# Three turns of a three-block decoder kernel get slot plans of their own, and its last batch other engines and banks

## The chip, the cores and the metric

The kernel runs on one core of a Trainium2 chip. A core has five engines with a queue each: TensorE (PE in the profile, PEld its weight loads), VectorE (DVE), ScalarE (ACT), GpSimd (POOL) and SyncE (SP), which here only issues DMAs. Each works its own instructions strictly in the order of the program and waits for the others by semaphores. The metric is the device time of one execution in microseconds; less is better.

## The reference

One decoder layer over x of 8 batches × 512 tokens × 256 features, 16 heads of 16. Cut to what matters:

```python
# 1: self-attention on amplitude and phase, causal
q_amp, k_amp = softplus(x @ Wq_amp.T), softplus(x @ Wk_amp.T)      # each normed by its head's rms
q_phi, k_phi = pi * tanh(x @ Wq_phi.T), pi * tanh(x @ Wk_phi.T)
scores = (q_amp*cos(q_phi)) @ (k_amp*cos(k_phi)) + (q_amp*sin(q_phi)) @ (k_amp*sin(k_phi))
x = layernorm(x + softmax(causal(scores * scale)) @ v @ Wo.T)
# 2: differential cross-attention on ctx, with a mask of 8 x 16 x 512 x 512 float32
attn = softmax(q1 @ k1 * SCALE + mask) - lam * softmax(q2 @ k2 * SCALE + mask)
out = attn @ v;  out = out / rms(out) * rms_scale * 0.2
x = layernorm(x + out @ W_o)
# 3: the 384 tokens of 512 with the highest score x @ w_router get gelu(x @ w_block); the others stay
x = layernorm(x + routed(x))
```

Every mask value has to be read (134 MB in all), since the kernel must know that it is zero; if it isn't, a slow path runs after the fast one.

## The kernel before

**Stages.** A batch passes four stages, one turn each: P projects amplitudes and phases and rotates them; A does self-attention, its norm and the projections of the cross-attention; X does the cross-attention and scans the mask; T does the rest (difference, rms norm, output projection, second norm, routing, feed-forward, third norm, store). Turn t works on batch t+2 in P, t+1 in A, t in X and t−1 in T, so the pipeline has 11 turns, t = −2 to 8. The first turn (−2) has only P of batch 0; the second (−1) has A of batch 0 and P of batch 1; turn 7 has X of batch 7 and T of batch 6; turn 8 has only T of batch 7.

**Order.** A turn is 64 slots. Tables of numbers (`SELF_START`, `K2_LATE`, `AMP` and so on, module constants) say in which slot each step stands, the same for all turns. Each engine has a function `body(turn)` that walks over the slots and writes down the steps of its own; so a table entry moves a step on every engine at once. In X every slot has one group of scores (`cross_group`), one `ex` activation of 128x1024 (`cross_exps`, L740), and every second slot the product with the values (`cross_values`, L1589). A quad is two heads, 8 slots. Its values gather in one PSUM bank, `psO[0]`; VectorE copies it out (`evacuate_cross`, L1030, in slot 8q+10), TensorE turns it back (`untranspose_cross`, slot 8q+11), and the next quad's first product, in the same slot 8q+11 and ahead of that, waits for the copy. Self-attention uses `psO[1]` in the same manner. All small products share two banks `psM`, in the order of the program.

**Mask.** It comes in 32 pieces of 512 KB per batch into two buffers (L468 on SP). VectorE scans a piece (`scan_mask`, L900) in the slots of `SCANS`; the load of the next but one piece waits for that scan. `send2` and `stack2`, which take split q and k of the cross-attention through a scratch in DRAM, stand in SP's queue between the mask loads.

**Self-attention's inputs.** P computes log parts on ScalarE (`log_part`, L760 to L764), softplus and squares on GpSimd (L585, L587), sums on VectorE (`sum_squares`, L963), the root `rs` on ScalarE, tanh and sines on ScalarE (`phases`), cosines on VectorE (L950, L952); GpSimd scales the amplitudes (L593) and multiplies with sines and cosines (`rotate`, L600, L602). `split_self` (L995 to L1006) splits one token block into two float16 terms, TensorE transposes it (`self_job`, L1448 with `stag`), VectorE copies queries (L927), ScalarE keys (L810). Half the heads are split early, half late, one turn on. In the first turn GpSimd also reorders the weights `w_q2` and `w_k2` (`order_weights`, L578), and VectorE and ScalarE prepare lambda.

**Norms.** Norms 2 and 3 are GpSimd's: the root (L628, L631) and the four blocks (L639); so are the squares ahead of the rms norm (L622) and the store (L644).

## Time and profile before

| | us |
|---|---|
| median of 3 runs | 1459.86 (1456.0 to 1460.28) |
| the profiled execution, own time | 1457.09 |
| its span, first to last instruction | 1455.5 |
| TensorE busy | 1186.8 (82%) |
| ScalarE busy | 898.8 (62%) |
| VectorE busy | 892.4 (61%) |
| GpSimd busy | 458.0 (31%) |
| mean granted TensorE clock | 0.944 of full speed |

The span is to be read by turns, since each is bound in its own way. The first self-attention group of the second turn starts at 59.7 us, the first cross-attention group of turn 0 at 157.6, and the `ex` activations of batch 7 run from 1285.2 to 1398.4. Turns 1 to 5 last about 166 us each. What comes after 1398.4 is the last batch alone.

### The profile page before, as it was taken

To read this page: it belongs to the slowest core of one execution; us is meant where nothing else is said; L and a number is where in the kernel's file an instruction comes from. 1 tells how busy PE (TensorE), PEld (TensorE's weight loads), DVE (VectorE), ACT (ScalarE), POOL (GpSimd) and SP (SyncE) were. 2 spreads that over 40 slices of the span, in tenths; PEclk is the share of its full clock that TensorE was granted. 3 is DMA by queue.
4 is the path that set the end of the run, shared out by engine and by line. 5 is a ranking of instruction groups with operands and counts; after the bars stand their busy time and mean duration, and the time that the engine had idled before them with its cause. 6 is when DMAs were issued, how large, how long until landed. Compare 5 with 4: busy or idle time off the path is not lost.

```text
span 1455.5 us, 21402 instructions
## 1 busy us (share of the span) xinstructions
PE 1186.8 (82%) x7586; PEld 498.7 (34%) x7586; DVE 892.4 (61%) x2346; ACT 898.8 (62%) x1011; POOL 458.0 (31%) x531
## 2 busy tenths in 40 slices
PE   5577789888998888988998888888898888977652
PEld 2334233324343343424333343424333243323121
DVE  3646455667567766667566765657567766455444
ACT  4443576685767757685667756676656857554540
POOL 4525112512253223612244222612244223002103
PEclk9698799999999999999999999999999999989986
DMA  4003475565747664574837655484746666776610
GB/s 161 10 1 71 137 176 153 129 191 131 183 127 164 170 152 121 133 202 119 195 114 161 172 149 144 116 217 118 170 123 138 188 135 187 181 201 163 201 64 17
DMA packets 104687, 206.86 MB, mean 142 GB/s; under 512 B 10368, under 2 KB 66048, under 8 KB 104576
## 3 DMA queue, kind: packets, MB, share of 16 engines
q1 hardware_dynamic: 103424, 201.24, 53.9%
q0 software_dynamic: 1152, 4.19, 0.7%
q8 instruction: 63, 1.03, 0.3%
q14 instruction: 48, 0.39, 0.1%
HBM read 184.43 MB, written 20.97 MB: 141 GB/s over the span
## 4 chain that ended last, share of the span: by engine, by line
PE 52%; DVE 22%; ACT 8%; issue 7%; DMA 5%; POOL 4%; SPq 0%; DVEq 0%; ACTq 0%; POOLq 0%
PE psM L1437 17%; PE psO L1589 10%; PE psM L1448 7%; PE psM L1506 7%; PE psS L1572 5%; PE psO L1554 3%; ACT ex L740 3%; DMA mask_t<-mask_dram 3%; PE psS L1539 3%; DVE mask_t L900 3%; POOL y L639 2%; ACT ex L732 2%; DVE stag L999 2%; DVE stag L1018 1%; DVE stag L995 1%
## 5 line engine op out<-in xcount | busy, mean ns | idle before, releaser
L740 ACT ACTIVATE ex<-psS 128x1024 f32<-128x1024 f32 x512 | 507.5, 1025 | 297.9 <-PE psS L1572 296.3
L1589 PE MATMUL psO<-ex,vals 128*17 128x512 f32 x2048 | 280.0, 619 | 29.3 <-DVE oT L1030 15.2
L613 POOL TENSOR_SCALAR_AFFINE_SELECT ex<-ex 128x256 f32<-128x256 f32 (+1 forms) x224 | 110.7, 509 | 516.6 <-ACT ex L732 516.5
L900 DVE SCALAR_TENSOR_TENSOR mask_t<-mask_t 128x512 f32<-128x512 f32 x256 | 181.9, 713 | 88.1 <-DMA mask_t<-mask_dram 87.8
L1572 PE MATMUL psS<-q_st,k_st 64*128 64x512 f16 x1024 | 197.5, 397 | 39.1 <-ACT ex L740 35.2
L732 ACT ACTIVATE ex<-psS 128x1024 f32<-128x1024 f32 x160 | 162.8, 1022 | 6.8 <-PE psS L1539 6.5
L1572 PEld LDWEIGHTS psS<-q_st,k_st 64*128 64x128 f16 x1024 | 46.3, 93 | 293.1 <-ACT ex L740 146.8
L1018 DVE CAST stag<-psM 128x512 f16<-128x512 f32 x64 | 44.2, 690 | 150.6 <-PE psM L1506 150.6
L1448 PE MATMUL psM<-ident,stag 128*128 128x128 f16 x1024 | 80.3, 231 | 67.9 <-DVE stag L1003 33.3
L1539 PE MATMUL psS<-q_st,k_st 128*128 128x384 f16 (+3 forms) x512 | 100.8, 312 | 24.4 <-ACT ex L732 16.1
L810 ACT ACTIVATE k_st<-psM 128x1024 f16<-128x1024 f16 x64 | 66.0, 1031 | 80.4 <-PE psM L1448 79.6
L1448 PEld LDWEIGHTS psM<-ident,stag 128*128 128x128 f16 x1024 | 64.2, 104 | 90.2 <-issue 46.7
L1554 PE MATMUL psO<-ex,vals 128*17 128x512 f32 (+3 forms) x1024 | 87.2, 436 | 2.0 <-POOL ex L613 1.5
L1448 PE MATMUL psM<-ident,oT 128*128 128x128 f32 x384 | 65.1, 298 | 26.9 <-DVE xT L1109 15.7
L639 POOL TENSOR_SCALAR y<-y,mv,rstd 128x256 f32<-128x256 f32 x64 | 83.0, 1308 | 1.7
L1048 DVE COPY o<-psM 128x272 f32<-128x272 f32 x64 | 28.2, 441 | 86.9 <-PE psM L1448 86.9
L628 POOL TENSOR_SCALAR rstd<-mv 128x4 f32<-128x4 f32 x24 | 8.1, 338 | 221.3 <-DVE mv L911 221.3
L1506 PE MATMUL psM<-xT,w_q 128*128 128x512 f32 x128 | 68.1, 657 | 11.1 <-DVE xT L1109 5.2
L1448 PEld LDWEIGHTS psM<-ident,oT 128*128 128x128 f32 x384 | 42.8, 147 | 93.1 <-issue 77.8
L585 POOL TENSOR_TENSOR work<-work 128x512 f32<-128x512 f32 x32 | 40.6, 1270 | 103.6 <-ACT work L764 102.0
L1437 PE MATMUL psM<-w_amp,xT 128*128 128x512 f32 x128 | 63.4, 619 | 7.8 <-DMA w_amp<-WkaT_dram 7.2
L1589 PEld LDWEIGHTS psO<-ex,vals 128*17 128x17 f32 x2048 | 35.0, 96 | 100.0 <-issue 82.6
(136 smaller groups left out, 1801.9 us busy)
## 6 DMA issues: line engine op xcount, KB each, us to landing
mask_t<-mask_dram SPq DMA_DIRECT2D x256, 512.0 KB, 4.8
scratch<-stag SPq DMA_DIRECT2D x64, 256.0 KB, 2.3
k_st<-scratch SPq DMA_DIRECT2D x128, 128.0 KB, 6.4
q_st<-scratch SPq DMA_DIRECT2D x128, 128.0 KB, 4.0
xT<-xT_dram SPq DMA_DIRECT2D x8, 512.0 KB, 7.5
x_tok<-x_dram SPq DMA_DIRECT2D x8, 512.0 KB, 6.0
ctxT<-ctxT_dram SPq DMA_DIRECT2D x8, 512.0 KB, 5.2
out_dram<-y POOLq DMA_DIRECT2D x8, 512.0 KB, 6.0
```

Source lines behind the costliest of these rows:

```text
L613: nc.gpsimd.affine_select(out=view, in_=view, compare_op=ALU.is_ge, fill=0.0, base=0, pattern=[[0, view.shape[1]], [1, P]], channel_multip ...
L639: nc.gpsimd.tensor_scalar(y[:, a, :], y[:, a, :], mv[:, n - 1, a, 0:1], rstd[:, n - 1, a:a + 1], ALU.subtract, ALU.mult).then_inc(sem[even ...
L732: nc.scalar.activation(ex1(g), pair(b, 1, g)[:, :], ACT.Exp, scale=1.0).then_inc(sem["exps1"], 1)
L740: nc.scalar.activation(ex2(g), pair(b, 2, g)[:, :], ACT.Exp, scale=DH ** -0.5).then_inc(sem["exps2"], 1)
L900: v.scalar_tensor_tensor(low, low, 0.0, high, ALU.not_equal, ALU.logical_or, accum_out=mask_bad[:, n:n + 1]).then_inc(sem["mask_seen"], 1)
L1437: i = mm(out, lhsT[:, c, :], w[:, c, w0:w0 + width], start=(c == 0), stop=(c == DC - 1))
L1448: i = nc.tensor.transpose(out[:, n * P:(n + 1) * P], src, identity)
L1506: i = mm(bank(b, use)[:, :], w[:, c, block_cols], srcT[:, c, :], start=(c == 0), stop=(c == DC - 1))
L1539: i = mm(pair(b, 1, n)[:, col:col + w], k1_st[:, h, kb * P:(kb + 1) * P], q1_st[:, h, kb * P:S], start=True, stop=True, skip_group_check=True)
L1554: i = mm(psO[1][32 * r:32 * r + VW, kb * P:S], vals1[:, kb, 4 * q + r, :], ex1(q * GROUPS1 + group)[:, col:col + w], start=(kb == 0), stop ...
L1572: i = mm(pair(b, 2, n)[:, j * BANK:(j + 1) * BANK], k_st[rows, h, kb * P:(kb + 1) * P], q_st[rows, h, :], start=True, stop=True)
L1589: ins = mm(psO[0][32 * stream:32 * stream + VW, :], vals2[:, kb, 2 * q + hh, :], ex2(2 * i + hh)[:, j * BANK:(j + 1) * BANK], start=(kb == ...
```

## The change

Three turns get their own tables, the last batch other banks and engines; the arithmetic stays as it is.

- The tables become fields of a class `Plan`; `STEADY` holds the numbers from before. `ALONE` is for turn −2, `FILL` for turn −1, one more for turn 7. Fields that are not named keep `STEADY`'s value.
- Turn −2: all amplitude blocks first, then all phases. For batch 0 VectorE multiplies with the cosines itself; `order_weights` goes to ScalarE; lambda is prepared in slot 62 of turn −1.
- Batch 7: odd quads of the cross-attention use `psO[1]` and `oT[:, 1]`; squares and both norms of T on VectorE, their roots on ScalarE; the first two token blocks are stored by SP, the others by GpSimd.

```diff
+STEADY = Plan()
+ALONE = Plan(AMP=each(0, 1), SUMS=each(4, 1), PHI=each(4, 1), V1=(8, 9), RS_AT=8, TRIG_AT=8, ROTATE_AT=9, COS_AT=10,
+             SPLIT1_EARLY={11: 0, 12: 1, 14: 2, 16: 3}, T1_EARLY={13: 0, 15: 1, 17: 2, 18: 3})
+FILL = Plan(SELF_START=(0, 5, 14, 19), SPLIT1_LATE={1: 0, 3: 1, 10: 2, 11: 3}, T1_LATE=each(10, 1), LOAD_X=0, LOAD_CTX=2,
+            K2_EARLY={15: 0, 17: 1}, V2_EARLY=20, PHI=each(14, 2), AMP={23: 0, 24: 1, 25: 2, 26: 3},
+            SUMS={25: 0, 26: 1, 27: 2, 28: 3}, ATT1_AT=28, WO1_AT=(29, 30), STATS1_AT=30, NORM1_AT=30, X1_AT=32, X1T_AT=33,
+            RS_AT=29, TRIG_AT=30, COS_AT=33, ROTATE_AT=32, Q2_EARLY={34: 0, 35: 1}, V1=(36, 37),
+            SPLIT1_EARLY=each(36, 2), T1_EARLY=each(38, 2))
+PLANS = {FIRST_TURN: ALONE, FIRST_TURN + 1: FILL}
+PLANS[B - 1] = Plan(K2_LATE={1: 0, 4: 1}, Q2_LATE={6: 0, 8: 1}, V2_LATE=10, MEAN_AT=9, RMS_AT=11, ATT2_AT=15, WO2_AT=(18, 20),
+                    STATS2_AT=20, NORM2_AT=21, ROUTE_AT=26, X2T_AT=28, SROW_AT=30, FFN_AT=32, GELU_AT=34,
+                    RANK_AT={32: (0,), 33: (1,), 34: (2,), 36: (3,)}, SELECT_AT=37, OUT_AT={38: (0,), 40: (1,), 41: (2,), 42: (3,)},
+                    STATS3_AT=44, NORM3_AT=46)
...
+        def cross_side(b, q):
+
+            return q % 2 if b.n == B - 1 else 0
...
+            def first_store(b):
+                wait(sp_, b, "out", 1)
+                sp_.dma_start(t["out"][b.at(1)].rearrange("(a p) d -> p a d", p=P)[:, 0:2, :], y[:, 0:2, :]).then_inc(out_first, 16)
...
+                if not b.exact and b.n == 0:
+                    return
                 wait(pool, b, "cos", a // 2)
                 nc.gpsimd.tensor_tensor(sn[:, a, :], sn[:, a, :], sp[:, a, :], ALU.mult).then_inc(sem["w_cos"], 1)
...
-                pool.dma_start(t["out"][b.at(1)].rearrange("(a p) d -> p a d", p=P), y[:]).then_inc(sem["out_st"], 16)
+                first = 2 if not b.exact and b.n == B - 1 else 0
+                pool.dma_start(t["out"][b.at(1)].rearrange("(a p) d -> p a d", p=P)[:, first:TB, :], y[:, first:TB, :]).then_inc(sem["out_st"], 16)
...
+            def last_rstd(b, n):
+                rsqrt(b, rstd[:, n - 1, :], mv[:, n - 1, :, 1], 1.0, LN_EPS, (f"aggr{n}", TB - 1), f"ln{n}_var", f"ln{n}_rstd")
...
+                    if not b.exact and b.n == 0:
+                        wait(dve, b, "cos", i)
+                        for a in range(TB)[h]:
+                            wait(dve, b, "amp_n", a)
+                            v.tensor_tensor(sn[:, a, :], sn[:, a, :], sp[:, a, :], ALU.mult).then_inc(sem["w_cos"], 1)
...
-                v.tensor_copy(oT[:, 0, :], psO[0][:, :]).then_inc(sem["oT2_sb"], 1)
+                v.tensor_copy(oT[:, cross_side(b, q), :], psO[cross_side(b, q)][:, :]).then_inc(sem["oT2_sb"], 1)
...
+            def last_squares(b):
+                wait(dve, b, "o2_diff", 0)
+                wait(dve, b.back(1), "out_st")
+                v.tensor_tensor(y[:], att2[:], att2[:], ALU.mult).then_inc(sem["o2_sq"], 1)
...
+            def last_normalise(b, n, event):
+                for a in range(TB):
+                    wait(dve, b, f"ln{n}_rstd")
+                    v.tensor_scalar(y[:, a, :], y[:, a, :], mv[:, n - 1, a, 0:1], rstd[:, n - 1, a:a + 1],
+                                    ALU.subtract, ALU.mult).then_inc(sem[event], 1)
...
-                    if q:
+                    if b.n == B - 1 and q == 1:
+                        wait(pe, b, "oT1_sb", QUADS1 - 1)
+                    elif b.n == B - 1 and q:
+                        wait(pe, b, "oT2_sb", q - 2)
+                    elif q:
                         wait(pe, b, "oT2_sb", q - 1)
```

In the order of instructions this shows at three places. **First turn, VectorE**, from the last amplitude block to the first split; `work<-psM` on L940 is the amplitude, on L944 the phase, L963 the sum, L969 the root, L958 the values. Before:

```order
L940 TENSOR_SCALAR work<-psM 128x512
L944 COPY work<-psM 128x512
L963 TENSOR_REDUCE ss<-work 128x32
L969 TENSOR_TENSOR rs<-rs,head_scale 128x4x16
L880 TENSOR_TENSOR ex<-ex 128x512
L882 TENSOR_REDUCE lam_sum<-ex 128x32
L958 COPY vals<-psM 128x32x16 x2
L950 TENSOR_TENSOR work<-work 128x1024
L952 TENSOR_SCALAR work<-work 128x1024
L950 TENSOR_TENSOR work<-work 128x1024
L952 TENSOR_SCALAR work<-work 128x1024
L995 CAST stag<-work 128x2x8x16 x2
```

And now, where L1022 is the phase, L1046 the sum, L1052 the root, L1041 the values, L1035 the new product with the cosine:

```order
L1022 COPY work<-psM 128x512
L1046 TENSOR_REDUCE ss<-work 128x32
L1041 COPY vals<-psM 128x32x16
L1052 TENSOR_TENSOR rs<-rs,head_scale 128x4x16
L1041 COPY vals<-psM 128x32x16
L1028 TENSOR_TENSOR work<-work 128x1024
L1030 TENSOR_SCALAR work<-work 128x1024
L1035 TENSOR_TENSOR work<-work 128x512 x2
L1028 TENSOR_TENSOR work<-work 128x1024
L1030 TENSOR_SCALAR work<-work 128x1024
L1035 TENSOR_TENSOR work<-work 128x512 x2
L1078 CAST stag<-work 128x2x8x16 x2
```

The last phase copy stands ahead of the last sum, a value copy ahead of the root; lambda is gone and four products came in. **Second turn, TensorE**, around the start of the third quad of self-attention (`psS<-q_st,k_st` of 128x512). Before:

```order
L1448 MATMUL psM<-ident,stag 128x128 x16
L1448 MATMUL psM<-ident,oT 128x128 x4
L1448 MATMUL psM<-ident,stag 128x128 x32
L1539 MATMUL psS<-q_st,k_st 128x512 x4
L1539 MATMUL psS<-q_st,k_st 128x384
L1539 MATMUL psS<-q_st,k_st 128x128
```

Now:

```order
L1547 MATMUL psM<-ident,stag 128x128 x32
L1547 MATMUL psM<-ident,oT 128x128 x4
L1640 MATMUL psS<-q_st,k_st 128x512 x2
L1536 MATMUL psM<-w_phi,xT 128x512 x2
L1640 MATMUL psS<-q_st,k_st 128x512 x2
L1607 MATMUL psM<-ctxT,w_k 128x512 x2
L1640 MATMUL psS<-q_st,k_st 128x384
L1640 MATMUL psS<-q_st,k_st 128x128
```

Phase and key projections, which stood further back, now stand between the score groups of quads 2 and 3. **Turn 7, VectorE**, slots 0 to 5; `mask_t` is a scan, `stag<-psM` the split of a key or query projection, `oT<-psO` the copy of a quad. Before:

```order
L900 SCALAR_TENSOR_TENSOR mask_t,mask_bad<-mask_t 128x512
L1030 COPY oT<-psO 128x512
L900 SCALAR_TENSOR_TENSOR mask_t,mask_bad<-mask_t 128x512
L1048 COPY o<-psM 128x4x68
L1070 RECIPROCAL work<-o 128x128
L1072 TENSOR_TENSOR work<-work,lam_w 128x128
L1054 TENSOR_SCALAR work<-o 128x128
L1056 SCALAR_TENSOR_TENSOR work,ok_n<-o,work 128x128
L1059 TENSOR_TENSOR ok_sum<-ok_sum,ok_n 128x1
L900 SCALAR_TENSOR_TENSOR mask_t,mask_bad<-mask_t 128x512
L1080 TENSOR_TENSOR o<-o,work 128x128x16
L1084 TENSOR_TENSOR att<-o 128x1024
```

Now:

```order
L978 SCALAR_TENSOR_TENSOR mask_t,mask_bad<-mask_t 128x512
L1101 CAST stag<-psM 128x512
L1103 TENSOR_TENSOR stag<-psM,stag 128x512
L1113 COPY oT<-psO 128x512
L978 SCALAR_TENSOR_TENSOR mask_t,mask_bad<-mask_t 128x512
L1131 COPY o<-psM 128x4x68
L1153 RECIPROCAL work<-o 128x128
L1155 TENSOR_TENSOR work<-work,lam_w 128x128
L1137 TENSOR_SCALAR work<-o 128x128
L1139 SCALAR_TENSOR_TENSOR work,ok_n<-o,work 128x128
L1142 TENSOR_TENSOR ok_sum<-ok_sum,ok_n 128x1
L1101 CAST stag<-psM 128x512
```

A split of a key projection stands ahead of the quad's copy, and a second one ahead of the third scan.

## Rows read from the trace of the kernel before

**Rows 1.** Busy time by stretch: stretch, length, each engine, PEclk, DMA share, GB/s
```profile
0.00:59.70 59.70, 28.14 (x113) 16.03 (x114) 34.18 (x66) 22.22 (x29) 31.85 (x39) 0.77 0.31 104
59.70:158.20 98.50, 74.71 (x452) 38.64 (x452) 51.04 (x125) 45.98 (x53) 37.67 (x50) 0.85 0.22 45
...
311.00:476.10 165.10, 143.98 (x948) 60.30 (x948) 109.95 (x289) 111.86 (x128) 57.28 (x64) 0.99 0.60 153
...
1285.20:1398.40 113.20, 85.00 (x498) 28.44 (x498) 58.98 (x164) 67.11 (x73) 16.72 (x14) 0.91 0.65 178
1398.40:1455.50 57.10, 16.90 (x66) 12.13 (x66) 26.04 (x82) 5.47 (x8) 15.71 (x14) 0.67 0.03 11
```

**Rows 2.** Timeline, first turn: start, length, engine, line, operation [idle before <-releaser]
```profile
24.57 0.68 DVE L944 COPY work<-psM 128x512 f32<-128x512 f32 x1
...
27.22 0.69 DVE L963 TENSOR_REDUCE ss<-work 128x32 f32<-128x512 f32 x1 [1.97 <-POOL work L587]
...
39.45 2.62 DVE L995 CAST stag<-work 128x256 f16<-128x256 f32 x2
...
55.19 0.48 DVE L995 CAST stag<-work 128x256 f16<-128x256 f32 x2
...
56.60 0.22 DVE L1006 COPY stag<-stag 128x256 f16<-128x256 f16 x1
...
59.69 1.86 PE L1539 MATMUL psS<-q_st,k_st 128*128 128x512 f16 x4 [1.21 <-ACT k_st L810]
```

**Rows 3.** Timeline, second turn
```profile
71.11 1.02 ACT L732 ACTIVATE ex<-psS 128x1024 f32<-128x1024 f32 x1 [0.72 <-PE psS L1539]
...
83.50 1.87 PE L1539 MATMUL psS<-q_st,k_st 128*128 128x512 f16 x4 [1.16 <-issue]
...
134.33 1.28 DVE L1109 COPY xT<-psM 128x512 f32<-128x512 f32 x2
...
135.66 3.78 PE L1506 MATMUL psM<-xT,w_q 128*128 128x512 f32 x4 [5.20 <-DVE xT L1109]
...
157.59 1.03 PE L1572 MATMUL psS<-q_st,k_st 64*128 64x512 f16 x4 [0.78 <-DMA q_st<-scratch]
```

**Rows 4.** Turn 7: who waited for whom (total, times, longest), then the timeline
```profile
ACT ex L740 <- PE psS L1572: 40.7, 19, 6.9
DVE mask_t L900 <- DMA mask_t<-mask_dram: 25.0, 14, 4.3
...
1327.04 1.02 ACT L740 ACTIVATE ex<-psS 128x1024 f32<-128x1024 f32 x1 [6.86 <-PE psS L1572]
...
1357.12 3.77 ACT L740 ACTIVATE ex<-psS 128x1024 f32<-128x1024 f32 x4 [1.08 <-PE psS L1572]
...
1372.30 0.69 DVE L900 SCALAR_TENSOR_TENSOR mask_t<-mask_t 128x512 f32<-128x512 f32 x1 [4.29 <-DMA mask_t<-mask_dram]
...
1396.68 0.69 DVE L900 SCALAR_TENSOR_TENSOR mask_t<-mask_t 128x512 f32<-128x512 f32 x1 [1.35 <-DMA mask_t<-mask_dram]
```

**Rows 5.** Timeline, turn 8 and one row of the second turn; last the landing of stores
```profile
122.41 1.38 DVE L917 TENSOR_SCALAR x_tok<-x_tok,mv,rstd 128x256 f32<-128x256 f32 x4 [0.94 <-POOL rstd L631]
...
1407.10 1.89 POOL L622 TENSOR_TENSOR y<-att 128x1024 f32<-128x1024 f32 x1 [38.45 <-DVE att L1084]
...
1410.27 0.26 ACT L722 ACTIVATE work<-work 128x64 f32<-128x64 f32 x1 [11.89 <-DVE work L1089]
...
1422.43 0.23 POOL L628 TENSOR_SCALAR rstd<-mv 128x4 f32<-128x4 f32 x1 [13.45 <-DVE mv L911]
...
1423.90 5.60 POOL L639 TENSOR_SCALAR y<-y,mv,rstd 128x256 f32<-128x256 f32 x4
...
1443.46 0.23 POOL L628 TENSOR_SCALAR rstd<-mv 128x4 f32<-128x4 f32 x1 [13.96 <-DVE mv L911]
...
1450.03 0.86 POOL L644 DMA_DIRECT2D out_dram<-y  x1 [0.30 <-POOL y L639]
...
DMA to landing us min/median/max: 3.5/6.0/7.2
```

More of the change, by code:

```diff
@@ L3 @@
 import itertools
+from dataclasses import dataclass, field
 import numpy as np
@@ L69 @@
[L69 to L92 removed]
+@dataclass
@@ L233, in __init__ @@
             for n in range(SLOTS):
-                for stage, use, events in slot_uses(n):
+                for stage, use, events in slot_uses(turn.at, n):
                     b = turn.stage(stage)
@@ L240, in __init__ @@
                         last[k % 2] = [(b, *e) for e in events]
-                for stage, use in slot_jobs(n):
+                for stage, use in slot_jobs(turn.at, n):
                     b = turn.stage(stage)
@@ L252, in __init__ @@
                     groups += [(turn.X, "exps2", n)]
-                if turn.A is not None and n in SELF_AT:
-                    self.group[turn.A.n, 1, SELF_AT[n]] = len(groups), (groups[-2] if len(groups) >= 2 else None)
-                    groups += [(turn.A, "exps1", SELF_AT[n])]
+                if turn.A is not None and n in turn.at.SELF_AT:
+                    self.group[turn.A.n, 1, turn.at.SELF_AT[n]] = len(groups), (groups[-2] if len(groups) >= 2 else None)
+                    groups += [(turn.A, "exps1", turn.at.SELF_AT[n])]
         self.total = len(self.use)
@@ new lines, in body @@
+                    if X is not None and n in at.Q2_LATE:
+                        split2(X, "q2", 1, at.Q2_LATE[n])
+                    if A is not None and n in at.K2_EARLY:
+                        split2(A, "k2", 0, at.K2_EARLY[n])
+                    if A is not None and n in at.Q2_EARLY:
+                        split2(A, "q2", 0, at.Q2_EARLY[n])
+                    if P_ is not None and n in at.AMP:
+                        amplitudes(P_, at.AMP[n])
+                    if P_ is not None and n in at.PHI:
+                        phase_arguments(P_, at.PHI[n])
@@ new lines, in body @@
+                    if A is not None and n in at.K2_EARLY:
+                        project2(A, "k2", 0, at.K2_EARLY[n])
+                    if A is not None and n in at.Q2_EARLY:
+                        project2(A, "q2", 0, at.Q2_EARLY[n])
+                    if A is not None and n == at.V2_EARLY:
+                        cross_attention_values(A, 0)
+                    if P_ is not None and n in at.AMP:
+                        amplitudes(P_, at.AMP[n])
+                    if P_ is not None and n in at.PHI:
+                        phases(P_, at.PHI[n])
@@ L1676, in body @@
+                    if P_ is not None and n in at.V1:
+                        self_attention_values(P_, at.V1.index(n))
+                    if A is not None and n == at.X1T_AT:
                         wait(pe, A, "x1", TB - 1)
```

518 lines of the change are left out of this document (275 added, 243 removed).

## The prediction

> **What bounds the kernel now.** I read the stretches of the span first [rows 1], since the diff touches only the two turns ahead of the steady state, turn 7 and the last batch. In a steady turn TensorE is busy 144 of 165 us at a clock of 0.99: nothing of the change is in there, and I leave turns 0 to 6 as they are. The other stretches are bound otherwise. In the first 59.7 us TensorE is busy 28 and waits for a chain over ScalarE, GpSimd and VectorE. In the second turn it is busy 75 of 98.5 at 0.85. In turn 7 it is busy 85 of 113.2, and ScalarE idles 41 us waiting for scores [rows 4]. In the last 57.1 us one step follows another, and no engine is busy for half of it. So I take the timeline for each of the four, then the waits for turn 7.
>
> **First turn.** (a) The root waits for the last sum, which ends at 27.9 [rows 2]. With amplitudes ahead of phases the last amplitude comes three matmul blocks earlier, but VectorE keeps order: the last phase copy now stands ahead of the last sum. That copy started at 24.57 as the last of eight blocks, the eight blocks are the same, so the sum ends at 24.57 + 0.68 + 0.69 = 25.9: 2.0 us earlier. A value copy of about 0.65 now stands ahead of the scaling of the root, which leaves 1.4. (b) Four products with cosines move to VectorE, at about 0.65 each by the reduction of the same 128x512 (0.69): the first split starts at 39.45 − 1.4 + 2.6 = 40.6. (c) In return GpSimd is done by then. In the trace the first split ran against its products and the ordering of weights: its two casts took 2.62 us, and those of the last split, with GpSimd quiet, 0.48 [rows 2]. A quiet split lasts 55.19 to 56.82, so 1.63. Four of them and four query copies of 0.69 are 9.3 us of VectorE, and splits now stand ahead of copies, so TensorE's transposes lie beside them; the last transposes and the key copy add about 2.1. The second turn's first group starts at 52.0 instead of 59.69: **7.7 us gained**. The ordering of weights on ScalarE (eight copies, about 0.4 each between 0.26 for 64 columns [rows 5] and 1.02 for 1024 from PSUM [rows 3]) lies between the sines and the first key copy, where ScalarE would be idle; uncovered it would cost 3.3. Bounds of this turn: a gain of 4, if the products on VectorE and GpSimd's meet fully, to 9, if the splits start no later than before.
>
> The row of 2.62 against 0.48 shows VectorE held up while GpSimd works. The Trainium skill says the same ("SBUF — State Buffer", on contention between engines): the port pair of the two is locked for a whole instruction, also by a VectorE product with two SBUF inputs against a reading GpSimd one. That speaks against the new products of (b). By the rule the first two of them could each wait out one GpSimd product, which would make the gain of this turn about 2.5 smaller.
>
> **Second turn.** From its first group to that of the third quad it took 83.50 − 59.69 = 23.8 us [rows 3]: ten activations until 72.1, then 11.4 us for four rounds of split, transposes and copies, one after another. Two of the four splits now stand in slots 1 and 3, where VectorE is idle. That takes 2 × (1.63 + 0.69) = 4.6 us off, and the denser order a little more: **4.8 gained**. From there to turn 0 it took 74.1 us. TensorE's work up to the last amplitude block is now gapless, but it has more ahead of that block (two key projections, one value projection). Behind it stands a chain that the plan does not shorten: log part, squares, sum, root, sines, cosines, copy of the transposed x1 (ending 135.6), then queries, splits, transposes until 157.6, 22 us. In it the query projection ran at the low clock of 1.2 GHz, 3.78 us for 4 matmuls after TensorE had idled 5.2 [rows 3]. The idle time ahead of it stays, so does the low clock. The two query projections and the values now come first and the four splits after them, where before one split stood between. I take **0.3 gained**, with bounds of 4 lost (all four splits behind, at the low clock) and 4 gained. The lambda chain in slot 62 stands on ScalarE ahead of turn 0's first activation: **0.2 lost**, at most 1.5.
>
> **Turn 7.** Two floors. TensorE: 85 us busy. Mask: where VectorE waits for each piece, the ten scans from 1372.30 to 1396.68 lie 2.71 us apart, so 32 pieces need 87 us, with the start 88. It took 113.2. The surplus of 25 comes from serial waits: turn 7's slots are short, so a chain of T spaced for long slots (rms norm, GpSimd's norm) catches TensorE waiting, in one case for 6.86 us of ScalarE [rows 4]; splits of the late key and query projections and the ranking hold the scans, and so the loads. The plan spreads T over 46 slots instead of 33 and puts the projections first. The second half (from 1357.12) took 41.3 us with 13 pieces, a surplus of 6 over the mask's pace although part of T stood in it; I give each half a surplus of 5: 98 us, **15 gained**. The second bank gives little by itself: TensorE may run the next quad's first product early, but right behind it stands the turning back of the old quad, which waits for the same copy; that is 1 us of work for each late copy. Four splits (1.4 each) now stand ahead of early scans and of the copy of batch 6's last quad, which puts the first six scans about 4 us later; after that loads go at the mask's pace. Bounds: 5 gained (those 4 us and the early slots' waits are not made up) to 25 (the floor).
>
> **Last batch alone.** Squares: GpSimd 1.89 against 1.22 for VectorE with the shorter hand-over, −0.75. Norm 2: 1422.43 to 1429.50 on GpSimd is 7.1; the new way is two activations of at most 0.26 and four blocks that took VectorE 1.38 in the second turn [rows 5], with hand-overs 2.05. Of the 5.0 I give back 0.6, since routing products lay between GpSimd's blocks and now stand behind all four: −4.4. Norm 3 and hand-over: 1443.46 to 1450.03 is 6.6, against 2.05: −4.5. The store landed 3.5 after its issue, the shortest of all; half of it may save 0.7 (0 to 1.3). Nothing hides this chain, so all of it counts: **10.4 gained** (9 to 11.5). The extra table loads that one may fear don't arise, the roots use the set that is loaded, and gelu's load still ends ahead of the feed-forward.
>
> **Sum.** 7.7 + 4.8 + 0.3 − 0.2 + 15 + 10.4 = 38.0. The profiled execution took 1457.1, 1.6 more than its span: 1419. The median of the runs lies 2.8 above it. Predicted: **1421**.
>
> **Rivals.**
> 1. Turn 7 stays bound by its order (chance 0.2). For it: VectorE keeps evacuations, scans and splits in one queue, and each quad's turning back waits for the copy behind all scans before it. Against it: the late half of the turn already ran close to the mask's pace. Turn 7 gains 5 and the sum is 28: 1431.
> 2. Turn 7 reaches the mask's floor (0.12). For it: TensorE's 85 us fit. Against it: both floors are within 3 us of each other, and two nearly full queues that wait for each other seldom meet both. It gains 25: 1411.
> 3. The front gives half (0.15): the second turn's chain from the last amplitude to the queries is no shorter and the splits fall behind, 4 lost there, the first turn gains 6.5. Then the front gives 7 instead of 12.6: 1427.
> 4. Slower than before (0.03). Place: SP's queue in the first ten slots of turn 7. Four sends wait for splits, four stackings for the sends' landing, and mask loads stand behind them. If each of the eight cost the ring a wait of its own of 6 to 7 us, up to the longest ones in rows 4, turn 7 would grow by 50. It decides from the point where turn 7 lasts over 113.2 + 23 + 4.4 = 141 us. At 163 us the whole is 1487. Against it: the same eight stood in the ring before, and VectorE waited 25 us in all for masks.
> 5. The change does not do what it says (0.01): the slot numbers move steps but waits keep them where they were; then 1457.
>
> The forecast itself has 0.49.
>
> **Range and chances.** All upper ends together are 16 + 25 + 11.5, which no single case reaches; all lower ones 3 + 5 + 9 = 17. With rivals 1 to 3 inside, 8 in 10 is 1408 to 1435. A measurement of this kernel tells about 0.3%, 4.4 us, from no change. Faster 0.95, within it 0.02, slower 0.03.
>
> **What would show it.** First self-attention group near 52 and two casts of the first split near 0.5 us; third quad 19 us later; turn 0's first scores near 145; turn 7's activations over 98 us, with scans 2.7 apart through most of the turn; from the last activation to the end 46.7; steady turns still 165 to 166. I am wrong if scans in turn 7 still have gaps over 4 us in its first half, if the query projections of the second turn start more than 52 us behind the third quad, or if a steady turn changes by more than 1 us.

## The result, and the profile after

| | before | after |
|---|---|---|
| median | 1457.93 (4 runs, 1455.23 to 1460.28) | 1437.27 (4 runs, 1430.56 to 1444.05) |
| the profiled execution | 1457.09 | 1435.03 |
| its span | 1455.5 | 1433.4 |

The ratio is 0.9866, with a 95% interval of 0.9817 to 0.9914: faster by 1.3%, 20.7 us between the medians and 22.1 between the profiled executions, where I had forecast 38. The time lies above my range. I go through the same stretches as before, between the same marks; a cut is always the start of an activation that opens a stretch.

| stretch | before | after | change | forecast |
|---|---|---|---|---|
| start to first self activation | 60.7 | 52.3 | −8.4 | −7.7 |
| to the third quad's | 23.8 | 19.5 | −4.3 | −4.8 |
| to turn 0's first | 73.7 | 75.7 | +2.0 | −0.1 |
| turns 0 to 6 | 1127.0 | 1126.1 | −0.9 | 0 |
| turn 7, first to last activation | 113.2 | 110.5 | −2.7 | −15 |
| from there to the end | 57.1 | 49.3 | −7.8 | −10.4 |

So three steps were mis-sized, turn 7 by 12.3 us, the end by 2.6, the second turn's later part by 2.1. The rows of the changed kernel that answer to [rows 1], with the same columns (stretch, length, each engine, PEclk, DMA share, GB/s); the first cut lies 0.35 us ahead of the first score group, which starts at 51.65:

```profile
0.00:51.30 51.30, 25.54 (x112) 14.48 (x112) 29.10 (x65) 24.12 (x36) 22.67 (x27) 0.87 0.35 121
51.30:147.00 95.70, 70.45 (x452) 37.73 (x452) 55.52 (x127) 45.99 (x54) 38.25 (x50) 0.88 0.23 50
298.20:465.20 167.00, 145.21 (x948) 60.76 (x948) 111.12 (x295) 111.83 (x127) 57.72 (x64) 0.98 0.59 155
1273.60:1384.10 110.50, 84.46 (x498) 27.96 (x498) 59.12 (x162) 67.47 (x74) 17.10 (x14) 0.88 0.64 181
1384.10:1433.40 49.30, 18.97 (x66) 13.46 (x66) 30.15 (x95) 6.30 (x13) 0.71 (x1) 0.67 0.04 12
```

Turn 7 does the same work in nearly the same time, at 181 GB/s as against 178. Its waits (total, times, longest), to be read beside [rows 4]:

```profile
ACT ex L809 <- PE psS L1673: 38.9, 25, 12.0
DVE mask_t L978 <- DMA mask_t<-mask_dram: 36.0, 15, 5.3
...
PE psM L1547 <- DVE oT L1113: 15.6, 3, 10.4
```

ScalarE waits 38.9 us for scores instead of 40.7, and a single wait of 12.0 is new. VectorE waits 36.0 for masks instead of 25.0. The timeline of the changed kernel follows that one wait back, first ScalarE, then TensorE, then VectorE (a scan is `mask_t<-mask_t`, the copy of a quad `oT<-psO`):

```profile
1322.67 1.02 ACT L809 ACTIVATE ex<-psS 128x1024 f32<-128x1024 f32 x1 [12.04 <-PE psS L1673]
```

```profile
1320.97 1.12 PE L1547 MATMUL psM<-ident,oT 128*128 128x128 f32 x4 [10.43 <-DVE oT L1113]
```

```profile
1309.37 0.69 DVE L978 SCALAR_TENSOR_TENSOR mask_t<-mask_t 128x512 f32<-128x512 f32 x1 [5.26 <-DMA mask_t<-mask_dram]
...
1315.08 0.69 DVE L978 SCALAR_TENSOR_TENSOR mask_t<-mask_t 128x512 f32<-128x512 f32 x1 [5.02 <-DMA mask_t<-mask_dram]
...
1316.29 0.69 DVE L978 SCALAR_TENSOR_TENSOR mask_t<-mask_t 128x512 f32<-128x512 f32 x1 [0.51 <-DMA mask_t<-mask_dram]
...
1319.62 0.69 DVE L978 SCALAR_TENSOR_TENSOR mask_t<-mask_t 128x512 f32<-128x512 f32 x1 [2.63 <-DMA mask_t<-mask_dram]
...
1320.23 0.69 DVE L1113 COPY oT<-psO 128x512 f32<-128x512 f32 x1
```

The copy of the quad could go nearly 10 us earlier, when the last product (1309.50 to 1310.55) is done, but the last three of these scans still stand ahead of it in VectorE's order, and each waits for its mask. The masks are late because of SyncE's queue, here the whole of it over 20 us (`SPq`: start and time of issue):

```profile
1290.01 1.80 SPq L555 DMA_DIRECT2D k_st<-scratch  x4
1291.90 0.38 SPq L541 DMA_DIRECT2D scratch<-stag  x1
1292.33 0.47 SPq L531 DMA_DIRECT2D mask_t<-mask_dram  x1
1300.76 1.74 SPq L555 DMA_DIRECT2D q_st<-scratch  x4
1302.89 0.38 SPq L541 DMA_DIRECT2D scratch<-stag  x1
1303.33 0.46 SPq L531 DMA_DIRECT2D mask_t<-mask_dram  x1
1308.19 1.73 SPq L555 DMA_DIRECT2D q_st<-scratch  x4
1309.97 13.56 SPq L531 DMA_DIRECT2D mask_t<-mask_dram  x6
```

The third send (L541) goes out at 1291.90 and lands 8.8 us later; the stacking (L555) waits for it until 1300.76, and so does the mask load behind it, which goes out at 1303.33 although its buffer had been scanned and free since 1297.3. In the kernel before, the four sends of this turn landed in 2.1 to 3.2 us and stood 11 to 21 us apart.

In the second turn VectorE's norm and GpSimd's scaling of the next batch now start together. The changed kernel, to be read beside the 1.38 us of the same norm in [rows 5]:

```profile
114.18 4.25 POOL L648 TENSOR_TENSOR work<-work,rs 128x512 f32<-128x512 f32 x4
114.22 4.35 DVE L995 TENSOR_SCALAR x_tok<-x_tok,mv,rstd 128x256 f32<-128x256 f32 x4 [1.50 <-POOL rstd L688]
```

Four blocks take 4.35 us, three more than before, and the query projections start 54.4 us behind the third quad instead of 52.2. At the end, the matmuls of the last batch, beside a root and four blocks of a norm as they now are:

```profile
1399.79 6.06 PE L1536 MATMUL psM<-w_o,att_T 128*128 128x256 f32 x16 [0.69 <-ACT att_T L872]
...
1413.98 5.78 PE L1536 MATMUL psM<-w_ffn,att_T 128*128 128x256 f32 x16
```

```profile
1425.28 0.21 ACT L791 ACTIVATE rstd<-mv 128x4 f32<-128x4 f32 x1 [3.58 <-DVE mv L989]
1425.52 0.20 ACT L793 ACTIVATE rstd<-rstd 128x4 f32<-128x4 f32 x1
1425.76 1.38 DVE L1213 TENSOR_SCALAR y<-y,mv,rstd 128x256 f32<-128x256 f32 x4 [0.51 <-ACT rstd L793]
1426.52 0.39 SPq L522 DMA_DIRECT2D out_dram<-y  x1
...
1427.44 0.71 POOL L702 DMA_DIRECT2D out_dram<-y  x1 [53.01 <-DVE y L1213]
```

### The profile page after: what moved, and what is told of

The parts are those of the page before. It is cut to its first block, busy times and chain, and to the rows that moved or that the text cites. A ratio compares the mean times of both kernels' runs of the same rounds, so it can differ in the third digit from the quotient of the medians.

```text
span 1433.4 us, 21413 instructions
## 1 busy us (share of the span) xinstructions
PE 1180.5 (82%) x7586; PEld 496.5 (35%) x7586; DVE 896.7 (63%) x2359; ACT 902.1 (63%) x1023; POOL 437.2 (31%) x506
## 3 DMA queue, kind: packets, MB, share of 16 engines
q8 instruction: 62, 1.02, 0.3%
## 4 chain that ended last, share of the span: by engine, by line
PE 54%; DVE 22%; ACT 8%; issue 7%; DMA 5%; POOL 3%; SPq 1%; DVEq 0%; ACTq 0%
PE psM L1536 18%; PE psO L1694 11%; PE psM L1547 7%; PE psM L1607 6%; PE psS L1673 5%; PE psO L1655 4%; ACT ex L809 3%; PE psS L1640 3%; DMA mask_t<-mask_dram 3%; ACT ex L801 2%; DVE mask_t L978 2%; POOL y L696 2%; DMA scratch<-stag 2%; DVE stag L1082 2%; DVE work L1028 1%
## 5 line engine op out<-in xcount | busy, mean ns | idle before, releaser
L1547 PE MATMUL psM<-ident,stag 128*128 128x128 f16 x1024 | 76.2, 225 | 60.5 <-DVE stag L1086 25.2
L1640 PE MATMUL psS<-q_st,k_st 128*128 128x384 f16 (+3 forms) x512 | 97.9, 305 | 24.5 <-ACT ex L801 16.6
L1547 PEld LDWEIGHTS psM<-ident,stag 128*128 128x128 f16 x1024 | 60.8, 100 | 80.3 <-issue 47.1
L696 POOL TENSOR_SCALAR y<-y,mv,rstd 128x256 f32<-128x256 f32 x56 | 72.9, 1312 | 1.5
L1536 PE MATMUL psM<-w_o,att_T 128*128 128x256 f32 x256 | 67.2, 409 | 2.7 <-ACT att_T L872 1.4
```

The source lines that it names most:

```text
L696: nc.gpsimd.tensor_scalar(y[:, a, :], y[:, a, :], mv[:, n - 1, a, 0:1], rstd[:, n - 1, a:a + 1], ALU.subtract, ALU.mult).then_inc(sem[even ...
L1536: i = mm(out, lhsT[:, c, :], w[:, c, w0:w0 + width], start=(c == 0), stop=(c == DC - 1))
L1547: i = nc.tensor.transpose(out[:, n * P:(n + 1) * P], src, identity)
L1640: i = mm(pair(b, 1, n)[:, col:col + w], k1_st[:, h, kb * P:(kb + 1) * P], q1_st[:, h, kb * P:S], start=True, stop=True, skip_group_check=True)
```

## The experiments

Each kernel below is the changed kernel with one edit or a few. The stretches are read apart, so one profile answers for several places. No edit touches turns 0 to 6; they took 1125.0 to 1129.1 us in all profiles but that of the even scans, where they took 1133.6 (its execution, 1439.4, was the slowest of five, the other four lay at 1432.2 to 1433.2). In the table, "slots 0–10" and "10–20" are the parts of turn 7 up to its activations of slots 10 and 20, ratios are to the kernel before.

| | 3rd quad to turn 0 | turn 7 | slots 0–10 | 10–20 | tail | median | ratio (95%) |
|---|---|---|---|---|---|---|---|
| before | 73.7 | 113.2 | 16.9 | 27.9 | 57.1 | | |
| after | 75.7 | 110.5 | 18.3 | 30.8 | 49.3 | 1437.3 | 0.9866 (0.9817–0.9914) |
| turn 7 steady | 75.2 | 110.6 | 18.5 | 27.0 | 47.5 | 1435.2 | 0.9852 (0.9831–0.9872) |
| sends on GpSimd | 78.1 | 104.4 | 18.3 | 22.9 | 48.7 | 1433.6 | 0.9839 (0.9811–0.9867) |
| T spread only | 75.3 | 105.2 | 13.1 | 22.5 | 47.7 | 1430.8 | 0.9823 (0.9802–0.9844) |
| even scans | 76.6 | 104.2 | 18.2 | 20.7 | 49.7 | 1432.8 | 0.9833 (0.9813–0.9854) |
| three places | 73.6 | 111.7 | 18.3 | 31.6 | 48.2 | 1437.1 | 0.9862 (0.9841–0.9883) |
| busy TensorE | 80.2 | 108.0 | 18.3 | 28.5 | 50.8 | 1440.2 | 0.9887 (0.9865–0.9909) |
| T spread, even scans | 75.2 | 101.7 | 13.9 | 17.6 | 48.4 | 1427.8 | 0.9800 (0.9780–0.9821) |
| half the mask | 76.7 | 105.6 | 18.3 | 27.1 | 49.8 | 1431.8 | 0.9813 (0.9789–0.9836) |
| together | 76.0 | 101.7 | 13.1 | 18.5 | 47.2 | 1426.7 | 0.9788 (0.9755–0.9821) |
| together, sends on GpSimd | 73.1 | 113.1 | 14.0 | 20.6 | 47.0 | 1439.5 | 0.9871 (0.9833–0.9909) |
| weights on GpSimd | 75.2 | 110.3 | 18.2 | 30.3 | 48.2 | 1438.4 | 0.9870 (0.9842–0.9898) |
| second turn steady | 73.2 | 110.1 | 18.2 | 29.6 | 48.5 | 1436.7 | 0.9859 (0.9835–0.9882) |

Four profiles have turn 7 exactly as in the changed kernel (it, busy TensorE, and the last two rows): 108.0 to 110.5. A difference under some 2.5 us in that column is no finding. What the expectations call "the first twelve slots" is the time up to the scan of slot 12, the eighth: 26.0 before, 35.8 after. The activation of slot 12 itself starts 23.4 us into the turn before and 27.2 after.

### Turn 7: which part of its plan gives, and which takes

**Turn 7 back on the steady tables.**

```diff
-PLANS[B - 1] = Plan(K2_LATE={1: 0, 4: 1}, Q2_LATE={6: 0, 8: 1}, V2_LATE=10, MEAN_AT=9, RMS_AT=11, ATT2_AT=15, WO2_AT=(18, 20),
...
+PLANS[B - 1] = Plan()
```

> The changed kernel with turn 7 back on the steady tables; its front, its two banks and its end stay. Turn 7 (first to last activation) took 113.2 us before and 110.5 in the changed kernel. Theory A: the plan of turn 7 has two parts that cancel, T spread out (worth about 10) and the four late projections packed into slots 1 to 10, whose sends and stackings hold the mask loads in SP's queue (costs about 8). Then turn 7 is back at 112 to 114 and its first twelve slots take 26 us (before 26.0, changed 35.8). Theory B: the 2.7 us are those of the second bank, and the plan gives nothing: turn 7 stays at 110 to 111. The rest of the kernel: within 1 us of the changed one.

110.6: the plan as a whole gives nothing, which is what theory B says. But the next run shows that it is a sum of two parts.

**T spread, projections where they were.**

```diff
-PLANS[B - 1] = Plan(K2_LATE={1: 0, 4: 1}, Q2_LATE={6: 0, 8: 1}, V2_LATE=10, MEAN_AT=9, RMS_AT=11, ATT2_AT=15, WO2_AT=(18, 20),
+PLANS[B - 1] = Plan(MEAN_AT=9, RMS_AT=11, ATT2_AT=15, WO2_AT=(18, 20),
```

> The changed kernel with the late key, query and value projections of turn 7 back in their steady slots (6, 16, 20, 24 and 9); only T is spread. Theory A: sends stand 4 to 10 slots apart again, the loads are not held, first twelve slots 26 to 28 us, turn 7 at 101 to 105. Theory C (mask's pace): 108 to 111. Theory B (spreading T gives nothing, waits are elsewhere): 112 to 114.

105.2, and the eighth scan comes at 26.4, as theory A has it. The two runs differ only in where T stands: spreading it gives 5.4. This run and the changed kernel differ only in where the projections stand: packing them costs 5.3. Theory A's two parts that cancel are there, each about half of what I put for the first and two thirds of the second.

**Sends and stackings of turn 7 on GpSimd**, written into its function `body`, while SyncE leaves them out.

```diff
+                    if X is not None and X.n == B - 1:
+                        if n - 2 in at.K2_LATE:
+                            stack2(pool, X, "k2", 1, at.K2_LATE[n - 2])
...
+                        if n in at.K2_LATE:
+                            send2(pool, X, "k2", 1, at.K2_LATE[n])
```

> The changed kernel, but in turn 7 the four sends and the 16 stacking DMAs of batch 7's second half are issued by GpSimd's queue instead of SP's, in the same slots, with semaphores of their own; SP then holds only mask loads there. Theory A (SP's queue, that is, mask loads stand behind the stackings' waits for the sends to land): the first twelve slots take 26 to 29 us instead of 35.8, the stall of 12 us at slot 20 is gone, turn 7 takes 100 to 104. Theory C (the scans of the first half simply want masks faster than the DMA engines bring them, 16 pieces in 28 slots): still about 35 for the first twelve slots, turn 7 at 109 to 111. Against both: a DMA issued by GpSimd took 0.7 to 0.9 us of issue each, so its last stacking could be late for slot 32; that would show as a stall at slot 32.

104.4, just above theory A's range, with the eighth scan at 28.6, inside it. The gain is all in slots 10 to 20: 22.9 instead of 30.8. The first ten slots stay at 18.3, against 13.1 in the run before with the projections late: that is the projections' own work. The sends land no faster there (4.2 to 8.0 us), so what had cost was not their slowness but that loads stood behind it. The longest wait of each kind, after this edit:

```profile
ACT ex L824 <- PE psS L1690: 33.0, 26, 4.5
...
DVE mask_t L993 <- DMA mask_t<-mask_dram: 24.3, 16, 4.6
```

**Scans in every second slot.**

```diff
-PLANS[B - 1] = Plan(K2_LATE={1: 0, 4: 1}, Q2_LATE={6: 0, 8: 1}, V2_LATE=10, MEAN_AT=9, RMS_AT=11, ATT2_AT=15, WO2_AT=(18, 20),
+PLANS[B - 1] = Plan(SCANS=tuple(range(0, 64, 2)), K2_LATE={1: 0, 4: 1}, Q2_LATE={6: 0, 8: 1}, V2_LATE=10, MEAN_AT=9, RMS_AT=11, ATT2_AT=15, WO2_AT=(18, 20),
```

> The changed kernel with the 32 scans of turn 7 in every second slot (0, 2, ... 62) instead of crowded into its first half. Theory A (SP's queue): the loads are held as before, since the eight sends and stackings stand in the same slots, but fewer scans stand there, so 3 to 5 us less: 105 to 107. Theory C (the first half's scans want masks faster than they come): the first twelve slots take 24 to 27 us, turn 7 at 98 to 102. Evenly, a scan is due each 3.4 us at 110 us a turn, against the 2.7 us that a piece took where VectorE waited for each.

104.2: between A (105 to 107) and C (98 to 102), nearer to A. My reading, not tested by itself: with fewer scans among the first twenty slots fewer are there to wait, and fewer stand ahead of a quad's copy.

**Half of each piece of the last mask.**

```diff
-                sp_.dma_start(mask_t[:, n % 2, :], rows[:, (n % 2) * 2 * S:(n % 2 + 1) * 2 * S]
+                width = S if b.n == B - 1 else 2 * S
+                sp_.dma_start(mask_t[:, n % 2, 0:width], rows[:, (n % 2) * 2 * S:(n % 2) * 2 * S + width]
```

> The changed kernel with only half of each piece of batch 7's mask loaded (30 pieces of 256 KB instead of 512 in turn 7; half of that batch's mask is not read), same number of DMAs, waits and scans. If turn 7 waits for bytes (C), VectorE's waits for masks go and the first twelve slots take 25 us: turn 7 at 100 to 103. If it waits for the place of the loads in SP's queue (A), the send at slot 4 may still land faster than in 8.8 us, since less is in flight, but the loads still stand behind it: 105 to 108. If neither, 110.

105.6, as A expected. Half the bytes at 111 GB/s, and slots 10 to 20 still take 27.1, with a wait of 10.8 at the same place. The third send still took 7.0 us to land, and the eighth scan came at 32.7, where theory C had about 25. So bytes are not the main thing that the first half lacks; some 5 us of the turn hang on them.

```profile
1277.70:1383.30 105.60, 82.13 (x498) 27.37 (x498) 58.95 (x164) 67.41 (x74) 17.19 (x14) 0.92 0.44 111
```

**T spread and even scans, projections steady.**

```diff
-PLANS[B - 1] = Plan(K2_LATE={1: 0, 4: 1}, Q2_LATE={6: 0, 8: 1}, V2_LATE=10, MEAN_AT=9, RMS_AT=11, ATT2_AT=15, WO2_AT=(18, 20),
+PLANS[B - 1] = Plan(SCANS=tuple(range(0, 64, 2)), MEAN_AT=9, RMS_AT=11, ATT2_AT=15, WO2_AT=(18, 20),
```

> Turn 7 with T spread, the projections of batch 7 in their steady slots and the scans in every second slot, on the changed kernel. Each of three cures alone took 5 to 6 us off turn 7 (104.4 sends on GpSimd, 105.2 projections steady, 104.2 scans even). Theory A': they all loosen the same knot, mask loads late in the first twenty slots; then two together give little more than one: 102 to 104. Theory A'': they loosen different ones (loads held in SP's queue; more masks asked for than come) and add: 97 to 100, the time forecast for the plan.

101.7, just under the range of A' (102 to 104), so the cures mostly loosen the same knot. It is the shortest turn 7 of all; the run with everything together repeats it. The longest wait left is one of 6.8 ahead of slot 29, where routing scores and a quad's copy out of `psM` stand behind a scan in VectorE's queue: the scan at 1322.06 waited 4.15 us for its mask, and TensorE 4.60 for the copy behind it.

```profile
1322.06 0.69 DVE L978 SCALAR_TENSOR_TENSOR mask_t<-mask_t 128x512 f32<-128x512 f32 x1 [4.15 <-DMA mask_t<-mask_dram]
...
1324.64 0.44 DVE L1131 COPY o<-psM 128x272 f32<-128x272 f32 x1
```

```profile
1325.13 1.12 PE L1547 MATMUL psM<-ident,y 128*128 128x128 f32 x4 [4.60 <-DVE o L1131]
```

### Second bank, second turn's norm, last store

**Three places at once.**

```diff
-            return q % 2 if b.n == B - 1 else 0
+            return 0
...
+                        if P_.n == 1:
+                            wait(pool, A, "x1", TB - 1)
                         scale_amplitudes(P_)
...
-                        first_store(T)
...
-                first = 2 if not b.exact and b.n == B - 1 else 0
+                first = 0
```

> The changed kernel with three changes in places that are read apart. (1) Second turn: GpSimd's scaling of batch 1's amplitudes waits for VectorE's four blocks of norm 1, which in the changed kernel took 4.35 us beside it and 1.38 before. If they hold each other up, the norm takes 1.4 again, the query projections start 2 to 3 us earlier and turn 0 starts 1 to 3 us earlier after the third quad (75.7 in the changed kernel); if the norm is slow for another cause, it stays at 4.3 and all is later by the wait. (2) Turn 7: batch 7's quads all use one bank again. With the plan and two banks turn 7 took 110.5, with the steady tables and two banks 110.6, with those and one bank 113.2. If the bank was worth 2.6 by itself, 112 to 114; if the plan's slots cover it, 110 to 111. (3) End: the last store undivided, by GpSimd. It was costed at 0.7 gained by the halves: then the tail is 0.7 longer; if the landing is not what the end waits for, the same within 0.3, apart from the clock of TensorE there.

(1) The norm takes 1.38 again and the stretch 73.6, 2.1 less, although GpSimd now starts 1.1 us later and needs 6.9 us for its four blocks:

```profile
113.85 1.38 DVE L994 TENSOR_SCALAR x_tok<-x_tok,mv,rstd 128x256 f32<-128x256 f32 x4 [1.50 <-POOL rstd L686]
...
115.31 6.89 POOL L646 TENSOR_TENSOR work<-work,rs 128x512 f32<-128x512 f32 x4 [1.50 <-DVE x_tok L994]
```

(2) With one bank turn 7 takes 111.7, 1.2 to 3.7 above the four profiles with two. Before and the run on steady tables, alike but for the bank there, stand 2.6 apart. Both differences point the same way, but they are about as large as what is no finding; the worth of the bank stays open between 0 and 3. (3) From the last block of the norm to the end it is 6.3 us with halves and 6.4 undivided, and in the other profiles with halves 5.7 to 6.5. The halves land sooner (2.6 us after the last issue, not 3.6), but no gain of the end is to be seen.

**The second turn on the steady tables.**

```diff
-PLANS = {FIRST_TURN: ALONE, FIRST_TURN + 1: FILL}
+PLANS = {FIRST_TURN: ALONE}
```

> The changed kernel with the second turn back on the steady tables; the first keeps its own. It shows what the plan of the second turn gives from the third quad to turn 0, where I forecast 0.3 gained (0.1 with lambda) and 2.0 were lost. Theory: the loss is VectorE's norm 1 beside GpSimd's scaling (4.35 us instead of 1.38); with the steady tables the norm takes 1.4, the third quad comes 23.5 to 24 after the first group and turn 0 73.5 to 74.5 after that. Then the whole plan of this turn gave 4.3 − 2.0 = 2.3, and turn 0 starts at 149.5 to 150.5. Rival: the norm is slow there too, the loss is another: turn 0 75.5 or more after the third quad.

Third quad 24.9 after the first activation (expected 23.5 to 24), turn 0 73.2 after that, the norm at 1.38: the scaling starts only behind it there. The plan of this turn gives 5.4 and loses 2.5.

```profile
115.78 1.38 DVE L995 TENSOR_SCALAR x_tok<-x_tok,mv,rstd 128x256 f32<-128x256 f32 x4 [0.93 <-POOL rstd L688]
117.37 4.11 POOL L648 TENSOR_TENSOR work<-work,rs 128x512 f32<-128x512 f32 x4 [1.63 <-DVE rs L1052]
```

**The ordering of weights back on GpSimd**, out of ScalarE's `body` and into GpSimd's, behind `rotate`.

```diff
-                        if P_.n == 0:
-                            order_weights()
...
+                        if P_.n == 0:
+                            order_weights()
```

> The changed kernel with the ordering of the two weights (eight copies) back on GpSimd, behind its products, in the first turn. It tests the step that VectorE's splits were slow because GpSimd worked beside them: the first split's two casts took 2.62 us before, and would take over 2 again (0.5 in the changed kernel), and the first group of the second turn starts at 55 to 57 instead of 52.3. Rival: GpSimd's products slowed them, not its copies of weights: then the casts stay near 0.5, and the group at 52 to 53. From there on: within 1 us of the changed kernel, if the weights are in order by then.

Neither: the first split's casts take 0.88 instead of 0.49, and the first activation comes 1.4 later, at 53.7. The last sum starts within 0.04 us of the changed kernel's, so the delay arises behind it: the first split starts 0.7 later, the second 1.3. The copies of weights (6.2 us here, ending at 43.0) slow only what still runs beside them. The 2.62 us before were GpSimd's products alone, which now end ahead of the split; the ordering of the weights started only at 47.21 there, when the first split's casts (39.45 to 42.07) were long done:

```profile
47.21 1.53 POOL L578 COPY w_q<-ex 128x256 f32<-128x256 f32 x4
```

The same place with the weights on GpSimd again:

```profile
41.88 0.88 DVE L1078 CAST stag<-work 128x256 f16<-128x256 f32 x2
...
44.02 0.48 DVE L1078 CAST stag<-work 128x256 f16<-128x256 f32 x2
```

### TensorE's clock, and all of it together

**Useless matmuls in TensorE's waits**, 19 and 7 in turn 8, 15 and 8 in the second turn; the first place stands for the four.

```diff
+TAIL, HEAD = (19, 7), (15, 8)
...
+            def fill(k):
+                for i in range(k):
+                    mm(psS[i % 2][:, 0:BANK], ident[:], w_amp[:, 0, :], start=True, stop=True)
...
+                        if T.n == B - 1:
+                            fill(TAIL[0])
                         wait(pe, T, "att2")
```

> The changed kernel with matmuls of no use (128x512 float32, about 0.47 each at full clock, into the score banks) where TensorE otherwise waits: 19 and 7 in turn 8, ahead of the transposes of the rms norm and of x2, and 15 and 8 in the second turn, ahead of the transposes of x1 and of the query projections. They cost at most their overrun, about 1 us in each place. Theory: in the changed kernel the granted clock fell to 0.5 in these waits and what came then ran at 1.2 GHz: output projection 6.06, feed-forward 5.78, two groups of eight transposes 1.97 each. If it stays at 2.4 GHz they take 3.5, 3.5 and 1.05 each: 5 to 7 us less in the tail (49.3 to 42 to 44), and 2 to 4 us less ahead of turn 0. Rival: the clock falls for another cause than idle time, or the waits only grow by what the work shrinks: tail 49 or longer.

The theory on the clock holds for the last batch: from the last activation to the feed-forward it was granted 1.00, output projection 3.72 instead of 6.06, feed-forward 3.69 instead of 5.78. But one such matmul takes 0.87 us, not 0.47, and 19 of them 16.5, so they overran the waits, and the rival's tail of 49 or longer came: both stretches grew, to 80.2 and 50.8. The medians, 1440.2 and 1437.3, are too close to call this kernel slower than the changed one.

```profile
1388.83 16.47 PE L1717 MATMUL psS<-w_amp,ident 128*128 128x512 f32 x38
...
1406.92 3.72 PE L1539 MATMUL psM<-w_o,att_T 128*128 128x256 f32 x16 [0.74 <-ACT att_T L875]
```

**Together.** T spread, even scans, the scaling behind the norm, and 11, 4, 5 and 4 matmuls.

> What helped in its place, together, on the changed kernel: in turn 7 T spread, projections of batch 7 in their steady slots, scans in every second slot (alone 101.7 us for the turn); GpSimd's scaling after VectorE's norm 1 in the second turn (alone 73.6 from the third quad to turn 0); and the useless matmuls in half the number, since one took 0.87 us and not 0.47: 11 and 4 in turn 8, 5 and 4 in the second turn. If TensorE's clock is what the end lacks, the tail falls from 48 to 49 to 43 to 44 (two groups of transposes 0.9 less each, output projection and feed-forward 2.1 to 2.3 less each), and the stretch from the third quad to turn 0 to 69 to 71. Sum against the changed kernel's 1435.0 of the profile: 9 + 5 + 5 = 19 less, 1414 to 1419. Rival: the matmuls delay the chain as much as they speed it, 1425.

1426.7, where I had expected 1414 to 1419: the rival's 1425 came. By its ratio it is faster than the changed kernel by about 0.8% (the two intervals just touch), but no better than the run with T spread and even scans alone, whose median is 1427.8. Turn 7 repeats at 101.7. The stretch ahead of turn 0 took 76.0, not 69 to 71. The tail is 47.2, not 43 to 44, and one less than without. The output projection shrinks to 3.72, but the feed-forward, which ran at the low clock again behind four matmuls and a wait of 1.5, to 5.38 only. In the next run it took 3.69, and the tail was 47.0. Of the 1.7 only 0.5 arrive, since VectorE ranks the tokens beside the feed-forward, and where that is faster the ranking ends last: from its start to the first store it is 12.1 us in one run and 11.6 in the other.

**Together, with sends and stackings on GpSimd.** The edit of the second run on top.

> The same as the run with all of it together, and the four sends and 16 stackings of turn 7 on GpSimd's queue as well. Theory A'' (each loosens a knot of its own): turn 7 at 98 to 100 instead of 101.7. Theory: with sends 4 to 10 slots apart, none stands ahead of a load for long and the queue no longer matters: 101 to 103, or 1 to 2 longer, since GpSimd's norm of batch 6 stands behind the waits. Everything else equal to the other within 1 us.

113.1, where neither theory went above 105: what cured turn 7 with the projections early harms it with the projections in their steady slots. GpSimd's queue holds batch 6's second norm; the third send had landed 46.5 us into the turn, but its stacking went out at 50.6, behind the norm, and ScalarE waited 9.9 us at slot 32 for the last of the queries.

```profile
1315.68 0.73 POOL L509 DMA_DIRECT2D scratch<-stag  x1 [5.12 <-DVE stag L1123]
...
1319.49 5.51 POOL L705 TENSOR_SCALAR y<-y,mv,rstd 128x256 f32<-128x256 f32 x4
1324.95 2.20 POOL L527 DMA_DIRECT2D q_st<-scratch  x4
1327.15 0.74 POOL L509 DMA_DIRECT2D scratch<-stag  x1
1332.24 2.13 POOL L527 DMA_DIRECT2D q_st<-scratch  x4 [4.36 <-DMA scratch<-stag]
```

## Why the prediction was right and wrong

- **First turn: right** (8.4 against 7.7). The sum ended earlier than forecast, the first split started at 41.17 (forecast 40.6), its casts took 0.49, the first score group came at 51.65 (52.0). That is 8.0 by the score group; the other 0.4 up to the activation is clock, its four matmuls in 1.02 us and not 1.86. In the other profiles with this front the activation came at 51.9 to 54.3. That VectorE's new products would meet GpSimd's was right as well: the first two took 2.24 us, the last two, with GpSimd quiet, 1.29. The step "GpSimd is done by then" carried the gain; of it the weights' move to ScalarE is 1.4, by the run that undoes it. One reading behind it was wrong: the first split did not run against the ordering of weights, only against the products.
- **Second turn to the third quad: right** (4.3 against 4.8); undone, the stretch is 5.4 longer.
- **Second turn, the rest: wrong**, +2.0 where I had −0.1. The step that failed is "the plan does not shorten" this chain, so nothing happens to it: I priced splits and idle time, and not that the root now comes early enough for GpSimd's scaling to start together with VectorE's norm. It did, and the norm took 4.35 instead of 1.38. Two runs show it, one that holds the scaling back and one that leaves the second turn as it was. The Trainium skill ("SBUF — State Buffer", on contention between engines) says that VectorE and GpSimd lock their shared port pair for a whole instruction. The trace agrees for VectorE: each of its blocks, 0.41 us undisturbed, now lasts 1.14 to 1.16 and ends 0.15 behind one of GpSimd's. GpSimd hardly lost by it, 4.25 us for its four against 4.11 in the run with the second turn on the steady tables. I had used that rule on the first turn only.
- **Turn 7: wrong**, 2.7 gained where I had 15. The step that failed is that the four splits, ahead of early scans, put "the first six scans about 4 us later; after that loads go at the mask's pace". The third to fifth scan came 4.4 us later, as said, the sixth 7.5. After that loads did not go at the mask's pace: they stood behind stackings that waited 2 to 9 us each for a send. I had named that very place in rival 4 and dismissed it with "the same eight stood in the ring before"; there the sends stood 11 us or more apart, here 6 to 11. The price was neither 0 nor 50 but 5 to 8: 5.3 by putting the projections back, 6.1 by moving the sends to another queue, 7.9 of it in slots 10 to 20. And the spreading of T, for which I took 15 net, is worth 5.4 by itself. "I give each half a surplus of 5" took the pace of VectorE's waiting scans for a pace that the whole turn can keep; the best turn 7 here, 101.7, still has 30.7 us of waits for masks in it. Rival 1, "turn 7 stays bound by its order" with a gain of 5, is the case that came, and what it gave for it, each quad's turning back behind the copy behind all scans, is the 12 us wait of the rows above. It deserved more than 0.2. Of my signs of being wrong two came: the sixth scan started 5.8 us behind the fifth, the eighth 7.5 behind the seventh, and the query projections of the second turn started 54.4 us behind the third quad.
- **Last batch: right in its large terms**, 7.8 against 10.4. Squares gave 0.7, norm 2 4.6 with the routing products behind it, and norm 3 with its hand-over went from 6.6 to 2.2, as forecast. Short by 2.6 for two things. The store's halves gave nothing instead of 0.7: from the last store's issue to the end it was 5.5 us before and 6.0 after. And TensorE fell to the low clock in this stretch in either kernel, but for longer after: output projection 6.06 instead of 5.24, feed-forward 5.78 instead of 4.74. I took both for constants; 1.5 of the 1.9 us arrive in the chain. That part is the luck of a profile: in the eight other profiles with this last batch the output projection took 5.2 to 6.7, and the stretch 47.5 to 49.8.
- **Range.** My lower gain of 17 for all terms at their ends was outside the range of 1408 to 1435. With rival 1 and a weaker front counted together it would have reached the 1437. Two small slips in the sums change nothing: 1419.1 and 2.8 make 1422, and the upper ends of the front add up to 17.6, not 16.

## What to carry to other kernels

When steps are packed together, price the queue that serves them and not the engine alone: an instruction that waits for a landing costs everything behind it in its queue that wait, and the landing itself took anything from 2 to 9 us here. A cure of that kind, another queue, is good only as long as nothing there waits at the wrong time. And when a chain is made shorter, look what it will now run beside: an engine that shares something with it may have been out of its way only by being late.
